# State space on one Trainium2 core: columns ordered by step, then batch, and an output pair's addition placed inside the next step

## The diff under test

The columns of xT, xpad, xc, xs, zs and xD are ordered within each group of 8 batches by step and then batch: column 512 g + 8 t + b. `keep_next` therefore writes each element 8 words from the last, and does it in two instructions a pair of pairs, since the pattern has one dimension more. xpad becomes one row of (3 + 64) x 8 columns a tile, and a tap shifts by 8 columns. x16, xs and the z part are addressed without a rearrangement; sel is loaded by one DMA in its stored order. xd keeps its order by batch, so L1226 and L1274 read PSUM 8 words apart (they are L1225 and L1272 in the new kernel). In the loop, `gate` multiplies runs of 32 elements, and `through` reads whole runs of 64 elements and writes runs of 8. `add` of a pair completed in step t stands in step t + 1 behind h2 of group 1.

```diff
             def keep_next(g):
                 act.wait_ge(ln2.turned, g + 1)
-                act.activation(xT[:, :, 2 * g * P:(2 * g + 2) * P].rearrange("p k (n t) -> p k n t", n=2),
-                               bank(psum, g % 4).rearrange("p (n k t) -> p k n t", n=2, k=2), ACT.Copy).then_inc(ln2.kept, 1)
+                to = xT[:, :, g // 2 * 8 * T:(g // 2 + 1) * 8 * T].rearrange("p k (t b) -> p k b t", b=8)
+                for k in range(2):
+                    ins = act.activation(to[:, k, 4 * (g % 2):4 * (g % 2) + 4, :].rearrange("p (n b) t -> p n b t", n=2),
+                                         bank(psum, g % 4).rearrange("p (n k b t) -> p k n b t", n=2, k=2, b=2)[:, k], ACT.Copy)
+                ins.then_inc(ln2.kept, 1)
...
-            xpad = sbs("xpad", [P, KD, GB, DC - 1 + T])
+            xpad = sbs("xpad", [P, KD, (DC - 1 + T) * GB])
...
+            PADS = (DC - 1) * GB
...
-                by_batch = a["sel"].rearrange("(h t b) s m -> h b t s m", h=2, b=GB)
-                for h in range(2):
-                    for b in range(GB):
-                        lo = 64 * h + 8 * b
-                        sp.dma_start(sel[lo:lo + 8, :, :], by_batch[h, b]).then_inc(sel_in, 16)
+                sp.dma_start(sel[:, :, :], a["sel"]).then_inc(sel_in, 16)
...
-                    v = x16[:, k, :, :, :].rearrange("p c h (b t) -> p h b c t", b=GB)
-                    ins = engine.tensor_tensor(v[:, 1], xs[g % 2][:, k, :].rearrange("p (b c t) -> p b c t", b=GB, c=TB),
-                                               v[:, 0], ALU.subtract)
+                    ins = engine.tensor_tensor(x16[:, k, :, 1, :], xs[g % 2][:, k, :].rearrange("p (c n) -> p c n", c=TB),
+                                               x16[:, k, :, 0, :], ALU.subtract)
...
-                                act.activation(xd[:, 0, g - 1, :, :].rearrange("p b t -> p (b t)"), psum[0:XR, 0:GT],
+                                act.activation(xd[:, 0, g - 1, :, :], psum[0:XR, 0:GT].rearrange("p (t b) -> p b t", b=GB),
...
-                    hi, lo = (xd[:, h, g, :, :].rearrange("p b t -> p (b t)") for h in range(2))
-                    dve.tensor_tensor(lo, psum[0:XR, 0:GT], hi, ALU.subtract).then_inc(xd_kept, 1)
+                    hi, lo = (xd[:, h, g, :, :] for h in range(2))
+                    dve.tensor_tensor(lo, psum[0:XR, 0:GT].rearrange("p (t b) -> p b t", b=GB), hi, ALU.subtract).then_inc(xd_kept, 1)
...
-                            dve.scalar_tensor_tensor(v, xpad[:, k, :, j:j + T], cw[:, k, j:j + 1], v, ALU.mult,
+                            dve.scalar_tensor_tensor(v, xpad[:, k, j * GB:j * GB + GT], cw[:, k, j:j + 1], v, ALU.mult,
...
             def gate(f):
-                z = zs[:, :, :].rearrange("p k (g b t) -> p (k g) t b", g=NG, t=T)[:, :, 4 * f:4 * f + 4, :]
+                z = zs[:, :, :].rearrange("p k (g n) -> p (k g) n", g=NG)[:, :, 4 * GB * f:4 * GB * (f + 1)]
                 dve.wait_ge(y_turned, f + 1)
-                dve.tensor_tensor(z, psT.rearrange("p (k t b) -> p k t b", t=4, b=GB), z, ALU.mult).then_inc(gated, 1)
+                dve.tensor_tensor(z, psT.rearrange("p (k n) -> p k n", n=4 * GB), z, ALU.mult).then_inc(gated, 1)
...
                     dve.scalar_tensor_tensor(h2[g][:, :], psU[g], Bb[:, g, t:t + 1], h1[g][:, :], ALU.mult,
                                              ALU.add).then_inc(h2_done, 1)
+                    if g == 1 and t > LAG and (t - LAG) % KD == 0:
+                        add((t - LAG) // KD - 1)
                 if t % 4 == 2 and 0 < f < NHF - 1:
                     own_c(f + 1)
                 if t % 4 == 3 and f:
                     gate(f - 1)
-                if t >= LAG and (t - LAG) % KD == KD - 1:
-                    add((t - LAG) // KD)
...
-                z, x = (v[:, :, g * GT:(g + 1) * GT].rearrange("p k (b t) -> p k b t", b=GB)[:, :, :, i * 8:i * 8 + 8]
+                z, x = (v[:, :, g * GT + 8 * GB * i:g * GT + 8 * GB * (i + 1)].rearrange("p k (t b) -> p k t b", b=GB)
                         for v in (zs, xD))
-                o = zt[:, :, i * 8 * B:(i + 1) * 8 * B].rearrange("p k (t b) -> p k b t", b=B)[:, :, g * GB:(g + 1) * GB, :]
+                o = zt[:, :, i * 8 * B:(i + 1) * 8 * B].rearrange("p k (t b) -> p k t b", b=B)[:, :, :, g * GB:(g + 1) * GB]
```

More of the change, by code:

```diff
@@ L1189, in copy_x @@
                         act.wait_ge(taps, 16 * g)
-                    act.activation(xpad[:, :, :, DC - 1:],
-                                   psum[:, 0:2048].rearrange("p (k b t) -> p k b t", k=KD, b=GB),
+                    act.activation(xpad[:, :, PADS:], psum[:, 0:2048].rearrange("p (k n) -> p k n", k=KD),
                                    ACT.Copy).then_inc(x_copied, 1)
@@ L1242, in _ @@
                         for k in range(KD):
-                            ins = act.activation(x16[:, k, :, 0, :].rearrange("p c (b t) -> p b c t", b=GB),
-                                                 xs[g % 2][:, k, :].rearrange("p (b c t) -> p b c t", b=GB, c=TB), ACT.Copy)
+                            ins = act.activation(x16[:, k, :, 0, :], xs[g % 2][:, k, :].rearrange("p (c n) -> p c n", c=TB), ACT.Copy)
                         ins.then_inc(x_hi, 1)
@@ L1254, in _ @@
             def _(pool):
-                pool.memset(xpad[:, :, :, 0:DC - 1], 0.0).then_inc(pad_set, 1)
+                pool.memset(xpad[:, :, 0:PADS], 0.0).then_inc(pad_set, 1)
                 for g in range(NG):
@@ L1321, in _ @@
                     for k in range(KD):
-                        dve.tensor_scalar(xc[:, k, :].rearrange("p (b t) -> p b t", b=GB), xpad[:, k, :, DC - 1:],
+                        dve.tensor_scalar(xc[:, k, :], xpad[:, k, PADS:],
                                           cw[:, k, DC - 1:DC], cb[:, k:k + 1], ALU.mult, ALU.add).then_inc(taps, 1)
@@ L1328, in _ @@
                             dve.wait_ge(taps, 16 * g + 4 * j + k + 1)
-                            v = xc[:, k, :].rearrange("p (b t) -> p b t", b=GB)
-                            dve.scalar_tensor_tensor(v, xpad[:, k, :, j:j + T], cw[:, k, j:j + 1], v, ALU.mult,
+                            v = xc[:, k, :]
+                            dve.scalar_tensor_tensor(v, xpad[:, k, j * GB:j * GB + GT], cw[:, k, j:j + 1], v, ALU.mult,
                                                      ALU.add).then_inc(taps, 1)
@@ L1578, in output @@
                     ins.then_inc(out_done, 1)
-            pe.wait_ge(sel_in, 16 * 2 * GB)
+            pe.wait_ge(sel_in, 16)
             spread_x(0)
```

## What the kernel has to compute

```python
xz = x @ W_in.T
x_proj, z = jnp.split(xz, 2, axis=-1)
xp = jnp.pad(x_proj, ((0, 0), (D_CONV - 1, 0), (0, 0)))
x_conv = conv_b + sum((xp[:, k:k + l, :] * conv_w[:, k] for k in range(D_CONV)))
x_conv = _silu(x_conv)
x_dbl = x_conv @ W_xproj.T        # B and C (16 each) and dt
...
def step(h, inp):
    x_t, dt_t, B_t, C_t = inp
    ...
    h = jnp.clip(A_bar * h + B_bar * x_t[:, :, None], -100.0, 100.0)
    y_t = jnp.einsum('bds,bs->bd', h, C_t)
    return (h, y_t)
...
y = y * _silu(z) + x_conv * D_param
return y @ W_out.T
```

## The kernel as it stood

| what | us |
|---|---|
| median of 3 runs | 2602.94 |
| lowest and highest | 2600.12, 2607.39 |
| profiled execution, span from first to last instruction | 2605.3 |
| attention, to the projection's first product | 0 to 1915.5 |
| projection, to the loop's first h2 | 1915.5 to 2034.2 |
| loop, to its last h2 | 2034.2 to 2241.2 |
| end of state space, gate of the experts | 2241.2 to 2282 |
| experts | 2282 to 2605.3 |

### One profiled run, no edit

The page is one execution under the profiler, slowest core; times in us unless marked ns, Lnnn a source line. Parts: engine busy times, 40 slices in busy tenths (PEclk is TensorE's granted clock), DMA queues, the critical chain, the costliest instruction groups (busy, mean ns, idle before and its releaser), DMA issues. The chain is left out here.

```text
span 2605.3 us, 59585 instructions
## 1 busy us (share of the span) xinstructions
PE 2463.5 (95%) x23988; PEld 1541.3 (59%) x23988; DVE 1761.7 (68%) x3205; ACT 1201.7 (46%) x2037; POOL 1798.6 (69%) x1483
## 2 busy tenths in 40 slices
PE   5999999999999999999999999999987788899998
PEld 3666666666666666666666666666544122366665
DVE  5766666666666666666666666666666899766665
ACT  3343343344434334443434344343346788556665
POOL 5877777877777777777777777777511688565553
PEclk8999999999999999999999999999999899999999
DMA  7899989989999898999999999999840000021221
GB/s 207 178 183 184 185 180 174 194 173 187 179 187 179 177 193 171 187 179 185 182 188 183 177 189 178 183 183 188 172 99 1 21 1 1 14 74 55 60 59 43
DMA packets 1061619, 373.42 MB, mean 143 GB/s; under 512 B 983936, under 2 KB 1031680, under 8 KB 1061216
## 3 DMA queue, kind: packets, MB, share of 16 engines
q1 hardware_dynamic: 1061344, 369.61, 70.1%
HBM read 122.02 MB, written 4.19 MB: 48 GB/s over the span
## 5 line engine op out<-in xcount | busy, mean ns | idle before, releaser
L570 PE MATMUL psum<-yN,hT 128*128 128x384 f16 (+1 forms) x3328 | 838.2, 327 | 10.4 <-DMA lT<-xT 6.5
L571 PE MATMUL psum<-yN,lT 128*128 128x192 f16 (+1 forms) x3328 | 815.9, 246 | 0.0
L553 PE MATMUL psum<-yT,Q 128*128 128x512 f16 (+2 forms) x4096 | 744.8, 334 | 0.0
L553 PEld LDWEIGHTS psum<-yT,Q 128*128 128x128 f16 x4096 | 377.2, 97 | 374.3 <-issue 87.7
L509 POOL TENSOR_TENSOR pl<-prob,ph 128x1601 f16<-128x1601 f32 x128 | 414.3, 3237 | 222.5 <-DVE ph L852 222.5
L843 DVE TENSOR_REDUCE mx<-psum 128x1 f32<-128x801 f32 (+1 forms) x512 | 500.5, 988 | 88.9 <-PE psum L553 83.7
L509 POOL TENSOR_TENSOR xT<-xT 128x1601 f16<-128x1601 f32 x128 | 413.5, 3231 | 175.4 <-DVE xT L852 130.0
L570 PEld LDWEIGHTS psum<-yN,hT 128*128 128x128 f16 (+1 forms) x3328 | 325.7, 98 | 219.4 <-issue 13.6
L730 ACT ACTIVATE xT<-psum,nb 128x1601 f32<-128x1601 f32 x128 | 204.4, 1597 | 509.8 <-DVE nb L845 505.6
L730 ACT ACTIVATE prob<-psum,nb 128x1601 f32<-128x1601 f32 x128 | 204.4, 1597 | 508.6 <-DVE nb L845 504.4
L571 PEld LDWEIGHTS psum<-yN,lT 128*128 128x128 f16 (+1 forms) x3328 | 326.3, 98 | 6.2
(11 more groups left out here) (195 smaller groups left out, 3348.3 us busy)
## 6 DMA issues: line engine op xcount, KB each, us to landing
stage<-in_ctxN SPq DMA_DIRECT2D x96, 384.0 KB
wnat<-in_WF SPq DMA_DIRECT2D x31, 512.0 KB, 4.2
stage<-in_ctxT SPq DMA_DIRECT2D x32, 400.5 KB
stage<-in_ctxT SPq DMA_DIRECT2D x64, 200.2 KB
stage<-in_ctxT SPq DMA_DIRECT2D x32, 400.0 KB
stage<-in_ctxT SPq DMA_DIRECT2D x64, 200.0 KB
OT<-Oh SPq DMA_TRANSPOSE x256, 2.8
Q<-in_WkS SPq DMA_DIRECT2D x8, 256.0 KB, 7.6
```

The source lines that it names most:

```text
L553: ins = pe.matmul(psS[:, lo:hi], Q[p % 2][:, q, b, tt * P:(tt + 1) * P], yT[b][:, y, lo:hi], start=False, stop=(n == 3))
L570: pe.matmul(psO[:, 0:2 * CTX], hT[G % 2][0:k, n, :], yN[b][0:k, n, :], start=(n == 0), stop=False)
L571: ins = pe.matmul(psO[:, 0:CTX], lT[G % 2][0:k, n, :], yN[b][0:k, n, 0:CTX], start=False, stop=(n == JN - 1))
```

## Expected

VectorE was taken to bound the state space loop, with one wait, for TensorE. From 2602.94 us, 19.7 off for loop and tail (11.0 + 9.6 - 0.9) and 5.35 added for writing xT gave 2588.6 us, range 2581 to 2596.

## On the chip

The changed kernel takes 2587.60 us, median of 4 runs (2584.32 to 2589.71). The kernel before took 2605.16 beside it (4 runs, 2600.12 to 2611.28). In a later session the same two kernels stood at 2594.89 (5 runs, 2588.24 to 2595.97) and 2601.78 (11 runs): 0.9969, interval 0.9957 to 0.9981. So the saving by the medians is 17.6 us in the first session and 6.9 in the later one.

The account below looks back on a forecast made before the run.

Parts of the forecast that it names:

- The bound: State space loop: VectorE sets the pace, its one wait being 10.1 us for TensorE's L1575 over the additions.
- The addition: Loop: moved two h2 later, it no longer waits for TensorE, with 0.3 us to spare; eleven additions give 11.0 us.
- GpSimd's term: Loop stretches with L1519: GpSimd limits five of them to a smaller gain, a cost of 0.9 us.
- what is late next: Loop: which engine limits after the change; TensorE fits by 0.3 us, GpSimd costs 0.9 us, ScalarE has some 11.1 us.
- The gate: Loop and tail: L1419 on contiguous runs takes 691 ns instead of 1330, giving 9.6 us in all.
- The write of xT: End of attention: ScalarE's split copies with single-word targets delay L748 and the last pair, a cost of 5.35 us.
- The projection: Projection stage: contiguous inputs gain nothing and PSUM reads 8 words apart cost nothing, so 0.
- Both penalties: Rival: strided access costs time on ScalarE's xT writes and on PSUM reads too, 2591.8 us; chance 0.18.
- no ScalarE penalty: Rival: ScalarE's strided writes of xT cost nothing for the stride, 2583.4 us; chance 0.18.
- gate unchanged: Rival: the gate's price in the loop is not the stride, so 9.6 us stay away, 2597.3 us; chance 0.07.
- Engines too close: Rival: in the loop GpSimd's stretches stay longer and TensorE's rooms of 0.3 us are eaten, 2595.3 us; chance 0.10.
- slower case: Rival: the split, strided xT copies ahead of L748 cost so much that the kernel is slower, 2612 us; chance 0.04.

Follow-up runs that it names:

- e1: The changed kernel with the addition back at the end of its own step, so only the column order is changed; 2596.62 us, ratio 0.9979.
- e2: The kernel before with only the addition moved behind group 1 of the next step; 2591.07 us, ratio 0.9965.
- e7: The changed kernel with xT copied in runs of four words and ScalarE's copy of the sums one step later; 2588.15 us, ratio 0.9952.
- e3: The kernel before with only the new `keep_next`, two copies a pair writing single words 8 apart; 2603.13 us in a single run.
- e4: The kernel before with each xT copy cut in two, still written contiguously in the old order; 2605.01 us in a single run.
- a_again: The changed kernel once more, unaltered, in the later session; 2594.89 us.
- e5: The changed kernel with the xT copies writing runs of four words and reading PSUM 64 words apart; 2587.86 us, ratio 0.9942.
- b_again: The kernel before once more, unaltered, in a later session; 2599.8 us.

## Review

### Why the prediction was right, point by point

The time, the sign and the size came out in the first session: 2588.6 forecast, 2587.60 measured, range 2581 to 2596. As a saving it was 14.3 forecast from 2602.94, and 17.6 measured from 2605.16. In the later session the kernel stood at 2594.89, near the range's upper end, and the saving was 6.9, less than half of the forecast. The sum is better than its terms, because two of them were off in opposite directions.

- **The bound** was right. VectorE's one wait in the loop was the 10.1 us, and e1 and e2 show each saving alone.
- **The addition** (11.0): the wait went entirely. The cover, two h2 and 0.3 us of room, was enough; TensorE was never late. But e2's loop gained 8.7, not the 10 to 11 that the wait and GpSimd's term leave. The step that failed is "what is late next": the room was counted for TensorE and GpSimd, while ScalarE was passed over with its 11.1 us of work in 11.78. Its copy of the sums stands in front of one h1, and an average load says nothing on that. I also took L1413's 0.19 as fixed, and beside GpSimd's clip it became 0.39 (2101.30 to 2101.69), some 1.0 us over five periods. The 0.05 us of latency from h1 to h2 in the GpSimd term was a guess that no row showed; it is 0.10 wherever h2 waits for h1.
- **The gate** (9.6 with the tail's 0.64): 679 ns against 691 assumed, the tail gave 0.54, and the loop 7.7 in e1, where 9.0 less GpSimd's share were forecast. The price of the stride was right.
- **Loop and tail together**: 19.7 forecast, 17.5 measured (16.93 + 0.54). e7 recovers 1.7 of the 2.2 with the copy of the sums one step later.
- **The write of xT** (5.35): this is the term mis-sized. The mechanism is right: L748 waits, and single words cost ScalarE time. But I took VectorE's gate for the price, 1.25 ns an element, and that element is both read and written with the stride. ScalarE's write alone costs some 0.8 ns, and the split 0.05 a pair and not 0.11. The pitch of 0.54 that I added them to also held waits for TensorE, 0.4 us in the row of seven, which the slower copies took up. Instead of 4.6 + 0.75 it is 2.0 + 0.48 = **2.5 us**. The table shows 3.3, since TensorE's chain between L748 and the last copy took 0.8 longer, at the lower clock; in e3, e4 and a_again it is 7.10, 6.92 and 7.77, before 6.46. e4 has the old target, so the stride alone does not make it, but the four longest all come with single words. TensorE's clock was in no term.
- **The projection** (0): right for the strided PSUM reads, 597 and 672 ns. The 3.0 us that the stage gave in the profile were in no term, and a_again shows them gone. Without them the profiled span would be 2590.9.
- **The rivals.** "Both penalties" is out by L1225; "no ScalarE penalty" by e3 beside e5; "gate unchanged" by its 679 ns. "Engines too close" was the one with a grain of truth: 2.2 us of its 6.7 did come, through ScalarE's copy and L1411 and not through TensorE. The slower case needed 2.5 us a pair, and 0.4 came.

So the forecast had 2.2 us too much gain in the loop and 2.8 too much cost at xT, which cancel; the chain's 0.8 and the projection's 3.0 were in no term. That the medians agree to 1 us is partly luck, and the terms are what was tested.

### What to carry to other kernels

Work that waits at the end of a step can be moved inside the next one when the row of its producer ends ahead of the new place, but then read, instruction by instruction, what the other engines have queued there; a load under 100% is no proof of room. Let the innermost loop of a ScalarE copy run along the target in SBUF, four words were enough here, and let PSUM take the stride. Before a few us are credited to a change, look at the same stage in a second profile of the same program: here one stage alone moved by 8 us.

### What the runs showed that was not expected

- **A stage that moves by itself.** The projection took 113.08 and 121.12 us in two executions of the changed kernel, 116.05 and 114.01 in two of the one before. Two things make it: TensorE's granted clock behind 2.8 to 3.6 us of idle time (0.66 to 1.00), and which of VectorE and GpSimd is held up (0.7 us a group). The two sessions' ratios, 0.9939 and 0.9969, may well differ by this: between the two profiled executions of the changed kernel the span grew by 6.3 us and this stage by 8.0. One execution of each session was profiled, so it is not shown for the others.
- **It may not be chance alone.** Counting the first three groups of each execution, GpSimd was the one held up in 15 of 24 with the new column order (eight executions with GpSimd's share in place) and in none of the 15 with the old (five executions). But the first two of the eight, this kernel's first profile and e1, show none in six, and all six later ones some; of the old order only b_again falls in the later sessions. Whether the column order or the session brings it stays open. If it is the order, the change has a cost of about 2 us at most that the prediction put at nothing.
- **A short instruction can cost what its neighbour has left.** L1411 needs 0.28 us, and it took 0.42 to 0.65 where a clip of GpSimd was under way at its start, ending 0.14 to 0.15 behind the clip each time.
- **Single words into SBUF.** ScalarE, 256 elements from PSUM: 0.264 us apart for contiguous targets and for runs of four words, 0.46 for single words 8 apart. PSUM read 8 or 64 words apart: no cost on ScalarE, and none on VectorE at 8.
